# Statistics and roots of both mixtures' tokens, made in the last rounds of the attention ahead of each

**Profiler page.** How to read it: one execution, slowest core, us unless ns; L and a number is a source line. 1 busy time by engine, 2 the same in 40 slices (tenths; PEclk the granted TensorE clock), 3 DMA queues, 4 the chain that set the end, 5 groups by cost and what they waited for, 6 DMA issues and landing times. The chain is left out here.

```text
span 1968.6 us, 38346 instructions
## 1 busy us (share of the span) xinstructions
PE 1796.7 (91%) x11912; PEld 1344.8 (68%) x11912; DVE 1507.4 (77%) x3063; ACT 1160.4 (59%) x2977; POOL 1152.2 (59%) x1158
## 2 busy tenths in 40 slices
PE   6888875999999999987999999998889998799998
PEld 3455553788888888864777777775545556588886
DVE  5899977887888778776676766665789997677876
ACT  5466645555555555552677777775456666455554
POOL 4677555776777677652333333334878875667764
PEclk9999987999999999998899999999999997799999
DMA  5111001756555656520000000000000000222212
GB/s 145 34 45 47 28 17 35 168 145 145 129 146 145 144 130 145 129 66 4 5 5 5 5 5 5 1 1 1 1 1 1 0 1 17 75 83 65 81 64 70
DMA packets 99708, 115.17 MB, mean 59 GB/s; under 512 B 18256, under 2 KB 55184, under 8 KB 99568
## 3 DMA queue, kind: packets, MB, share of 16 engines
q1 hardware_dynamic: 98192, 113.16, 22.5%
q10 hardware_dynamic: 1376, 0.30, 0.1%
HBM read 101.76 MB, written 3.28 MB: 53 GB/s over the span
## 5 line engine op out<-in xcount | busy, mean ns | idle before, releaser
L76 POOL TENSOR_TENSOR b_moe_hid_low<-b_moe_hid,b_moe_hid_high 128x512 fp32r<-128x512 f32 x256 | 331.9, 1297 | 172.0 <-ACT b_moe_hid_high L1046 170.0
L1052 ACT ACTIVATE bank<-bank 128x512 f32<-128x512 f32 x384 | 223.5, 582 | 338.7 <-PE bank L83 338.6
L1795 POOL TENSOR_TENSOR XC<-XC,c_recip 128x480 f32<-128x480 f32 x128 | 126.9, 992 | 301.4 <-DVE c_recip L1955 301.4
L1077 DVE TENSOR_TENSOR b_moe_gu<-bank,XC 128x512 f32<-128x512 f32 x256 | 176.7, 690 | 115.1 <-PE bank L83 99.4
L76 POOL TENSOR_TENSOR e_moe_hid_low<-e_moe_hid,e_moe_hid_high 128x512 fp32r<-128x512 f32 x128 | 165.8, 1295 | 83.8 <-ACT e_moe_hid_high L1046 83.0
L1911 ACT ACTIVATE XC<-bank,c_shift 128x120 f32<-128x120 f32 x512 | 177.3, 366 | 21.4 <-DVE c_shift L1945 21.4
L71 DVE CAST c_ts_high<-bank 128x480 fp32r<-128x480 f32 x128 | 84.2, 658 | 137.0 <-PE bank L83 136.3
L1082 DVE TENSOR_TENSOR b_moe_hid<-bank,b_moe_gu 128x512 f32<-128x512 f32 x256 | 177.0, 692 | 8.7
L1046 ACT ACTIVATE b_moe_hid_high<-b_moe_hid 128x512 fp32r<-128x512 f32 x256 | 159.8, 624 | 12.4 <-DVE b_moe_hid L1082 11.7
L1906 ACT ACTIVATE b_YT<-bank 120x512 f32<-120x512 f32 x128 | 76.6, 599 | 106.7 <-PE bank L1843 102.1
L1077 DVE TENSOR_TENSOR e_moe_gu<-bank,XC 128x512 f32<-128x512 f32 x128 | 88.4, 691 | 61.8 <-PE bank L83 50.9
(11 more groups left out here) (394 smaller groups left out, 5634.9 us busy)
## 6 DMA issues: line engine op xcount, KB each, us to landing
XC<-b_comb SPq DMA_DIRECT2D x256, 256.0 KB, 4.4
XC<-e_comb SPq DMA_DIRECT2D x64, 256.0 KB, 3.1
X<-in_x SPq DMA_DIRECT2D x8, 256.0 KB, 6.8
a_att_qs_high<-XC SPq DMA_DIRECT2D x32, 64.0 KB, 1.8
a_att_qs_low<-a_Q_low SPq DMA_DIRECT2D x32, 64.0 KB, 1.8
a_att_ks_high<-a_K_high SPq DMA_DIRECT2D x32, 64.0 KB, 1.8
a_att_ks_low<-a_K_low SPq DMA_DIRECT2D x32, 64.0 KB, 1.9
b_moe_w_gate<-in_b_wgT SPq DMA_DIRECT2D x8, 256.0 KB, 3.0
```

Of the source, the lines that this page charges most:

```text
L76: return eng.tensor_tensor(low.bitcast(F32R), x, high, ALU.subtract)
L1052: act.activation(gate_b[j % 4][:], gate_b[j % 4][:], ACT.Silu).then_inc(s_silu, 1)
L1077: dve.tensor_tensor(gu[j % 2][:], up_b[j % 2][:], comb[j // 2][:, (j % 2) // share, :], ALU.mult).then_inc(s_gu, 1)
L1795: pool.tensor_tensor(prob[r % 8], prob[r % 8], recip[:, r % 8, :].unsqueeze(2).broadcast_to([P, HG, NKV]), ALU.mult).then_inc(s_norm, 1)
```

**Starting point.**

| | us |
|---|---|
| median of 3 runs | 1969.17 (1969.08 to 1969.76) |
| the profiled execution's own time | 1970.38 |
| its span | 1968.6 |
| TensorE busy in the span | 1796.7 (91%) |
| VectorE busy | 1507.4 (77%) |
| ScalarE busy | 1160.4 (59%) |
| GpSimd busy | 1152.2 (59%) |

**Reference program.**

```python
x = x + tanh(g_xattn[0]) * L0_xattn(_layernorm(x), ctx, ...)   # attention "a", 16 heads
x = x + tanh(g_ffn[0]) * L0_ffn(_layernorm(x), ...)            # mixture "b": 64 experts, 6 of 4 groups, and a shared one
x = x + tanh(g_xattn[1]) * L1_xattn(_layernorm(x), ctx, ...)   # attention "c"
x = x + tanh(g_ffn[1]) * L1_ffn(_layernorm(x), ...)            # attention "dt", then mixture "e": 8 experts, 2 each
...
def _layernorm(x, axis=-1, eps=1e-05):
    m = jnp.mean(x, axis=axis, keepdims=True)
    v = jnp.var(x, axis=axis, keepdims=True)
    return (x - m) / jnp.sqrt(v + eps)
...
x = x + o @ w_up                                               # end of attention "dt"
t = _rmsnorm(x, g2).reshape(-1, D)
probs = jax.nn.softmax(t @ router_w, axis=-1)
```

**Change tried.** A new class `Ahead` holds the statistics and roots, and their tiles are made once at the top. In each attention's rounds 33 to 35 VectorE runs two of its steps a round and in round 36 one: a step gathers the quad before and takes the statistics of the next. GpSimd makes the roots of the first six quads at the end of its attention program. In `settle` VectorE takes the last quad's statistics, gathers the last two quads and then centres all quads one after another; GpSimd makes the last two roots ahead of its other work. The filling products of TensorE at the start of `settle` go from 20 to 8.

```diff
...
+        class Ahead:
...
+            def tiles(self, dve, q):
+                for b in range(4 * q, 4 * q + 4):
+                    i = dve.bn_stats(t_bn[:, b, :], self.src[:, b, :])
+                i.then_inc(self.s_bn, 1)
+
+            def gather(self, dve, q):
+                part = slice(4 * q, 4 * q + 4)
+                dve.wait_ge(self.s_bn, q + 1)
+                for b in range(4 * q, 4 * q + 4):
+                    i = dve.bn_aggr(t_mv[:, b, :], t_bn[:, b, :])
+                i.then_inc(self.s_mv, 1)
+                dve.wait_ge(self.s_mv, q + 1)
+                if self.centred:
+                    dve.tensor_scalar(t_var[:, part], t_mv[:, part, 1], EPS, None, ALU.add).then_inc(self.s_var, 1)
+                else:
+                    dve.tensor_tensor(t_square[:, part], t_mv[:, part, 0], t_mv[:, part, 0], ALU.mult).then_inc(self.s_sq, 1)
+                    dve.wait_ge(self.s_sq, q + 1)
+                    dve.scalar_tensor_tensor(t_var[:, part], t_square[:, part], EPS, t_mv[:, part, 1], ALU.add,
+                                             ALU.add).then_inc(self.s_var, 1)
+
+            def step(self, dve, k, s_out):
+
+                if k > 0:
+                    self.gather(dve, k - 1)
+                dve.wait_ge(s_out, 4 * k + 4)
+                self.tiles(dve, k)
+
+            def rest(self, dve):
+                self.tiles(dve, NQ - 1)
+                self.gather(dve, NQ - 2)
+                self.gather(dve, NQ - 1)
+
+            def roots(self, pool, q):
+                part = slice(4 * q, 4 * q + 4)
+                pool.wait_ge(self.s_var, q + 1)
+                pool.tensor_tensor(t_rstd[:, part], t_var[:, part], t_root[:], ALU.pow).then_inc(self.s_rs, 1)
...
                     over_rounds(pool, body, NB + 2)
+                    ahead.setup(pool)
+                    for q in range(NQ - 2):
+                        ahead.roots(pool, q)
...
+                        if isinstance(t, int) and NB < t <= NB + 3:
+                            ahead.step(dve, 2 * (t - NB) - 2, s_out)
                         if has(t):
...
+                        if isinstance(t, int) and NB < t <= NB + 3:
+                            ahead.step(dve, 2 * (t - NB) - 1, s_out)
+                        if isinstance(t, int) and t == NB + 4:
+                            ahead.step(dve, 6, s_out)
...
         own = ExitStack()
+        ahead = Ahead("b_route", X, True)
-        attend_both_ways("a_att", own, Q, K, V, NKV, small["a_wo"], X, sums, front)
+        attend_both_ways("a_att", own, Q, K, V, NKV, small["a_wo"], X, ahead, sums, front)
...
-                    for t in range(NQ + 4):
-                        if t < NQ:
-                            tile_stats(t)
-                        if 0 <= t - 1 < NQ:
-                            gather_stats(t - 1)
-                        if 0 <= t - 2 < NQ:
-                            variance(t - 2)
-                        if 0 <= t - 3 < NQ:
-                            mean_square(t - 3)
-                        if 0 <= t - 4 < NQ:
-                            centre(t - 4)
+                    ahead.rest(dve)
+                    for q in range(NQ):
+                        centre(q)
                     dve_scores(dve)
...
-                    pool.memset(root[:], -0.5).then_inc(s_root, 1)
+                    ahead.roots(pool, NQ - 2)
+                    ahead.roots(pool, NQ - 1)
                     pool_setup(pool)
...
-                    roots(0)
-                    roots(1)
                     for t in range(NQ + 6):
-                        if t + 2 < NQ:
-                            roots(t + 2)
...
-                    keep_busy(pe, bank[6], 20)
+                    keep_busy(pe, bank[6], 8)
...
+        ahead = Ahead("e_route", Z, False)
-        attend_both_ways("dt", own, QT, KT, V, P, small["d_up8"], Z)
+        attend_both_ways("dt", own, QT, KT, V, P, small["d_up8"], Z, ahead)
...
```

More of the change, by code:

```diff
@@ L108, in build @@
         XC = sb("XC", [P, NB, D])
+        t_bn = sb("t_bn", [P, NB, 6])
+        t_mv = sb("t_mv", [P, NB, 2])
+        t_square = sb("t_square", [P, NB])
+        t_var = sb("t_var", [P, NB])
+        t_rstd = sb("t_rstd", [P, NB])
+        t_root = sb("t_root", [P, 4])
         ident = sb("ident", [P, P])
@@ L162, in over_quads, with __init__, setup @@
                 body(q + 1, 1)
-        def attend_both_ways(tag, ctx, Q, K, V, nk, wo, dst, sums=None, front=None):
+        class Ahead:
+            def __init__(self, tag, src, centred):
+                self.src, self.centred = src, centred
+                self.s_bn = sem(tag + "_tile_stats")
+                self.s_mv = sem(tag + "_mean_and_variance")
+                self.s_sq = sem(tag + "_squared_mean")
+                self.s_var = sem(tag + "_variance_ready")
+                self.s_root = sem(tag + "_root_set")
+                self.s_rs = sem(tag + "_rstd")
+            def tiles(self, dve, q):
[25 more added lines that the diff above has]
+                self.gather(dve, NQ - 1)
+            def setup(self, pool):
+                pool.memset(t_root[:], -0.5).then_inc(self.s_root, 1)
+                pool.wait_ge(self.s_root, 1)
+            def roots(self, pool, q):
+                part = slice(4 * q, 4 * q + 4)
+                pool.wait_ge(self.s_var, q + 1)
+                pool.tensor_tensor(t_rstd[:, part], t_var[:, part], t_root[:], ALU.pow).then_inc(self.s_rs, 1)
@@ L174, in attend_both_ways @@
+        def attend_both_ways(tag, ctx, Q, K, V, nk, wo, dst, ahead, sums=None, front=None):
             clamp = sums is not None
@@ L1145, in pad_top, with settle @@
             i.then_inc(last_sem, 1)
-        def settle(tag, ctx, src, dst, gain, XT, combD, s_stored, gateT, ne, comb, scores, weights, shared=None):
+        def settle(tag, ctx, src, dst, gain, XT, combD, s_stored, gateT, ne, comb, scores, weights, ahead, shared=None):
             centred = dst is not None
[L1155 to L1160, removed]
             if centred:
@@ L1168, in settle @@
             stage = [sb(f"{tag}_stage{i}", [P, turns * P], ctx=ctx) for i in range(NQ)]
[L1169 to L1174, removed]
             s_scaled = sem(tag + "_scaled")
@@ L1205, in _ @@
                 def _(dve):
[L1206 to L1231, removed]
                     def centre(q):
                         if centred:
-                            dve.wait_ge(s_rs, q + 1)
+                            dve.wait_ge(ahead.s_rs, q + 1)
@@ L1236, in centre @@
                             for j in range(4):
                                 b = 4 * q + j
-                                i = dve.tensor_scalar(xn[q][:, j, :], src[:, b, :], mv[:, b, 0:1], rstd[:, b:b + 1],
+                                i = dve.tensor_scalar(xn[q][:, j, :], src[:, b, :], t_mv[:, b, 0:1], t_rstd[:, b:b + 1],
                                                       ALU.subtract, ALU.mult)
                             i.then_inc(s_scaled, 1)
-                    for t in range(NQ + 4):
-                        if t < NQ:
-                            tile_stats(t)
-                        if 0 <= t - 1 < NQ:
-                            gather_stats(t - 1)
-                        if 0 <= t - 2 < NQ:
-                            variance(t - 2)
-                        if 0 <= t - 3 < NQ:
-                            mean_square(t - 3)
-                        if 0 <= t - 4 < NQ:
-                            centre(t - 4)
+                    ahead.rest(dve)
@@ L1289, in scale @@
                             return
-                        act.wait_ge(s_rs, q + 1)
+                        act.wait_ge(ahead.s_rs, q + 1)
                         wait(act, s_turned, q - 1)
@@ L1293, in scale @@
                             b = 4 * q + j
-                            i = act.activation(xn[q][:, j, :], src[:, b, :], ACT.Copy, scale=rstd[:, b:b + 1])
+                            i = act.activation(xn[q][:, j, :], src[:, b, :], ACT.Copy, scale=t_rstd[:, b:b + 1])
                         i.then_inc(s_scaled, 1)
@@ L1547, in scalar_behind @@
                     act.activation(YT[:, (t - 3) * 512:(t - 2) * 512], cls.down_b[u], ACT.Copy).then_inc(s_sy, 1)
-        settle("b_route", own, X, XC, None, XT, b_combD, s_stored, small["a_gate"], E0, cw, b_scores, weights, Shared)
+        settle("b_route", own, X, XC, None, XT, b_combD, s_stored, small["a_gate"], E0, cw, b_scores, weights, ahead, Shared)
         own.close()
@@ L2275, in e_scores @@
             return dve_scores, act_scores, pool_scores, act_last, pool_setup, s_lg
-        settle("e_route", own, XC, None, small["g2"], XT, e_combD, s_stored, small["d_router"], E1, ew, e_scores, weights)
+        settle("e_route", own, XC, None, small["g2"], XT, e_combD, s_stored, small["d_router"], E1, ew, e_scores, weights, ahead)
         own.close()
```

**After the run.** New time over old: 0.9957, so close to no change.

| | before | changed |
|---|---|---|
| median of 12 runs, us | 1969.69 (1967.60 to 1978.04) | 1963.61 (1955.02 to 1969.47) |
| ratio, 95% interval | | 0.9957 [0.9945, 0.9969] |
| the profiled execution's own time, us | 1970.38 | 1966.70 |
| its span, us | 1968.6 | 1964.9 |

What follows compares the result with a forecast made beforehand. VectorE was taken to set the pace where the change acts. From 1969.2 us, 5 us came off in the first mixture and 0.7 in the second, giving about 1963.5 us; range 1959.5 to 1967.5.

Steps and rivals of the forecast that it cites:

- The earlier start comes through to the end: Routing windows of both mixtures: VectorE, busy 46.05 of 49.00 and 25.06 of 27.50 us, passes an earlier start on.
- The drain gives some of it back: First mixture's attention drain: steps of about 1.4 us overfill a 0.80 us gap, so the routing block begins 3 us later.
- Centring stays slow beside GpSimd: First mixture's settling block: three quads at 1.1 us, five at 2.5 to 3, ending about 277 instead of 282: 5 us gained.
- The mis-sized term: the second mixture: Second mixture: ScalarE scales at once, but later block, fewer fillers and half-clock TensorE close behind VectorE leave 0.7 us gained.
- the drain's growth: Attention drain ahead of the second mixture: its block was to begin about 3.8 us later.
- The roots' leaving GpSimd's queue: First mixture's settling block: the roots leave GpSimd, and the 2.47 us wait for the last root goes.
- The strongest way to the other side: Drains grow 3 and 4 us, centring stays slow, TensorE's clock falls earlier: kernel ends at 1971 us; chance of slower 0.06.

**Why the prediction was right.**

**The main cause.** The kernel got faster because the choice of the experts, in which VectorE sets the pace, starts earlier: the statistics of seven of eight quads moved from the block that waits for them into the drain of the attention ahead, where VectorE had holes. This is shown by the kernel with the same steps, the same roots and the same centring order but with all statistics back at the block's head, and 20 filling products of TensorE as before. It took 0.9997 times as long as before (0.9982 to 1.0011), and in the first mixture its choice of experts began 27.2 us after the block began, against 27.1 before and 17.5 to 19.6 in the changed kernel. That it had 20 filling products and not the 8 of the changed kernel does not explain this, since the changed kernel with 20 kept its gain (0.9957). The forecast, 1963.5 us, lay beside the median of 1963.61, and the sign and the cause were right. That the absolute time came so near was in part luck: by the ratio the gain is 8.5 us (6.1 to 10.8) where 5.7 were summed, 5 of them in the first mixture and 0.7 in the second.

**The earlier start comes through to the end.** This was forecast from VectorE being busy 46.05 of 49.00 us in the routing window. It held in the first mixture: from the first row of the choice to the start of its last reciprocal it took 49.9 and 51.1 us in two profiles with that mixture as before, and 51.1, 50.4 and 50.4 in three with the change, so that nearly all of the earlier start is kept.

**The drain gives some of it back.** Forecast: the block begins 3 us later in the first mixture, since a step of about 1.4 us does not fit into a hole of 0.80 us. Measured from the last row maximum it began 2.5 us later (22.6 us after it instead of 20.1). In the changed timeline the last additions stand directly behind the steps, with no idle time. VectorE's idle time ahead of the reciprocals and additions of the last rounds fell from 7.1 to 1.2 us: 5.9 us of the moved work went into holes, and what did not fit is the growth.

**Centring stays slow beside GpSimd.** Forecast: eight quads end about 5 us earlier, because five of them still cost 2.5 to 3 us. Measured: 17.94 and twice 15.85 us for all eight, against 15.2 us before. The choice began 5.0 us earlier after the attention's last row maximum where centring took 17.94 us, and 7.1 us earlier in the two profiles where it took 15.85. The whole stretch from that row maximum to the experts shortened by 6.2 us on average (from 110.9 to 104.7), where 5 had been forecast. That the cost is GpSimd's and not centring's own was shown by letting GpSimd begin after the last centring: the same 32 instructions then took 8.29 us, and the kernel took 0.9922 times as long as before.

The Trainium skill, page "SBUF — State Buffer", section "SBUF: two separate sides", says that VectorE, in a mode that uses two ports or with two inputs in SBUF (the latter only against a GpSimd instruction that reads SBUF), and GpSimd share one pair of ports, which whichever starts first holds for its whole instruction. The trace agrees for GpSimd's 128x512 subtractions: a centring, 340 ns by itself, that began at 264.00 us, behind a subtraction that ran from 263.95 to 265.31, took 1392 ns and ended at 265.39. In which mode the centrings ran, no run here shows.

**The mis-sized term: the second mixture.** It was put at 0.7 us, with the block beginning 3.8 us later and TensorE at half clock close behind VectorE. It measured 2.7 us on average (72.9 to 70.2 us from the last row maximum to the experts; with the second mixture alone changed, 71.1). The step that failed is the drain's growth, for which the prediction gave no row: the block began 2.4 us later (22.27 us after the last row maximum, 1620.86 to 1643.13, against 19.91, 1622.46 to 1642.37). The steps took up most of the holes: VectorE's idle time ahead of the reciprocals and additions of the last rounds fell from 7.3 to 0.7 us. ScalarE then scaled at once, 3.1 us earlier than before (22.25 us after the row maximum instead of 25.30); by a growth of 3.8 us it would have been 1.6. TensorE was no hindrance at the start: the first two turns of four tiles took 0.60 us each, against 0.68 and 1.06 before. During the fourth quad it fell to half clock, and the window's mean was 0.52 as before.

**Roots and fillers.** The roots' leaving GpSimd's queue took away the last wait for a root of 2.47 us, as forecast; by the kernel with all statistics back at the block's head, whose block is as long as before (27.2 us to the choice), the new order does not shorten the block while the statistics stay in it. Putting TensorE's filling products back from 8 to 20 left the time alike (0.9957 against 0.9957 and 0.9956): the second mixture's stretch was 1.7 us longer and the first one's 2.3 us shorter, in one profile.

**The strongest way to the other side did not come.** It wanted centring to stay as slow, the drain to grow by 3 and 4 us and TensorE's clock to fall earlier. Centring did stay slow and the drain grew by 2.5 and 2.4 us, but what left the block of the first mixture was larger: 27.1 less 17.5 to 19.6 us, so 7.5 to 9.6. In the second mixture TensorE's first two turns ran faster than before.

**What to carry to other kernels.**

A pipelined stage that drains has holes on the engine that the next stage waits for; look for work of the next stage whose input is already there, and count what a step overfills of each hole, since the last rounds then run at that engine's pace. Read such a change from the stage's own stretch between two instructions that both kernels share, and run the changed kernel with the work put back in place but in the new order: it tells the move from the order. When two engines slow each other, the cheaper fix can be to let the less urgent one begin later: here that was worth another 4.3 us of the stretch from the attention's last row maximum to the experts (104.7 to 100.4, the latter in one profile).

**What the runs showed of the hardware.**

**An unchanged stage strays as much as the change gains.** Between the experts' first gated product in the first mixture and the last row maximum of the attention ahead of the second, the code is the same in all kernels, and it took 1271.9 to 1279.3 us. Two profiles of the changed kernel itself differ there by 6.6 us. Part of it goes with TensorE's granted clock in the normalization ahead of the next attention, in windows of the first profile and of the second:

```profile
867.00:900.00 33.00, 26.58 (x136) 16.49 (x137) 25.63 (x109) 16.05 (x26) 13.87 (x13) 0.85 0.17 34
```

```profile
867.00:900.00 33.00, 22.02 (x135) 13.97 (x133) 31.04 (x113) 14.36 (x24) 18.94 (x15) 1.00 0.11 19
```

The first was granted 0.85 of full clock, the second 1.00. In the first profile's timeline of TensorE the same line takes about twice as long for a while:

```profile
882.83 1.03 PE L160 MATMUL bank<-filling 128*128 128x512 bf16 x4
884.29 1.12 PE L1666 MATMUL bank<-ident,cn_ys 128*128 128x128 f32 x4 [0.42 <-ACT cn_ys L1651]
885.34 2.02 PE L1673 MATMUL bank<-cn_wqT,cn_wkT 64*96 64x128 f32 x8
887.28 1.11 PE L1681 MATMUL bank<-ident,XC 128*128 128x128 f32 x4
888.20 1.91 PE L160 MATMUL bank<-filling 128*128 128x512 bf16 x4
```

Four fillers take 1.03 us at 2.4 GHz and 1.91 us at 1.2 GHz. From the turn of one centred quad to that two quads later it takes 9.45 us here (882.34 to 891.79) and 7.16 us in the second profile (879.06 to 886.22), so that this place alone accounts for about 2.3 of the 6.6 us. Just ahead of it TensorE had waited 2.33 us for a centred quad; the second profile has the same wait of 2.33 us, and its turns stay at 0.66 us. Why the clock fell in one execution and not in the other, with the same instructions, the runs do not show.

**GpSimd's small roots hardly held VectorE up.** In the kernel where GpSimd begins its other work after the last centring, two roots of 1.0 us each (128x4) ran from 257.24 to 259.32 us, over the first centrings, which begin at 257.55, and the longest of all centrings took 475 ns, 136 more than the shortest. So the sentence of the Trainium skill told above (page "SBUF — State Buffer", section "SBUF: two separate sides": held for the whole instruction) does not describe these roots; the measurement decides. Which part of a GpSimd instruction blocks VectorE was not tried.
